# Fused attention on one core: K and V of the next step are projected ahead of the second probability block's transposes

### What is the reference?

```python
q = jnp.einsum('bsd,ed->bse', x, Wq).reshape(bsz, seqlen, HQ, D)    # HQ 32, D 128
k = jnp.einsum('bsd,ed->bse', x, Wk).reshape(bsz, seqlen, HK, D)    # HK 8
v = jnp.einsum('bsd,ed->bse', x, Wv).reshape(bsz, seqlen, HK, D)
q = _rope(_rmsnorm(q, q_norm_w), pos)
k = _rope(_rmsnorm(k, k_norm_w), pos)
k_all = jnp.concatenate([k_cache[block_table].reshape(bsz, L, HK, D), k], axis=1)   # 512 + 128 keys
v_all = jnp.concatenate([v_cache[block_table].reshape(bsz, L, HK, D), v], axis=1)
scores = jnp.einsum('bqhd,bkhd->bhqk', q, repeat(k_all)) * SCALE
scores = jnp.where(valid, scores, -1e+30)
o = jnp.einsum('bhqk,bkhd->bqhd', softmax(scores), repeat(v_all))
x = x + jnp.einsum('bse,de->bsd', o.reshape(bsz, seqlen, HQ * D), Wo)
```

### Which lines change?

In a turn that begins a next step, `project_kv()` comes directly after `score(0)` and ahead of `turn_probs(n - 1, q, 1)`; before, it came directly after it. Its operations and waits are the same, and no other engine's order is touched.

```diff
                 if is_turn(n, 1):
                     turn_row(4)
+                if begins:
+                    project_kv()
                 if ends:
                     turn_probs(n - 1, q, 1)
                 if is_turn(n, STEPS):
...
                 if is_turn(n, STEPS + 1):
                     last_rest(0)
                     last_main(1)
-                if begins:
-                    project_kv()
                 if outs:
                     project_out((0, 1))
```

### Where does the old version spend its time?

The page is one execution under the profiler, slowest core; times in us unless marked ns, Lnnn a source line. Parts: engine busy times, 40 slices in busy tenths (PEclk is TensorE's granted clock), DMA queues, the critical chain, the costliest instruction groups (busy, mean ns, idle before and its releaser), DMA issues.

```text
span 1224.4 us, 30626 instructions
## 1 busy us (share of the span) xinstructions
PE 1198.3 (98%) x6904; PEld 1035.8 (85%) x6904; DVE 989.8 (81%) x2203; ACT 783.0 (64%) x1638; POOL 833.0 (68%) x1263
## 2 busy tenths in 40 slices
PE   6989999999999999999999999999999999999988
PEld 4768888888888888888888888888888888888877
DVE  7755788888888888888888888888888888888757
ACT  5546666666666666666666666666666666666644
POOL 4217777777777777777777777777777777777640
PEclk9989999999999999999999999999999999999999
DMA  5332233322333323333233332333332333323413
GB/s 197 99 81 67 70 86 86 86 70 80 85 87 85 79 70 86 85 86 86 62 87 85 86 85 67 81 86 85 87 77 72 87 85 86 78 71 82 154 69 138
DMA packets 234856, 106.63 MB, mean 87 GB/s; under 512 B 152657, under 2 KB 218450, under 8 KB 234706
## 3 DMA queue, kind: packets, MB, share of 16 engines
q1 hardware_dynamic: 232960, 104.56, 32.4%
q10 hardware_dynamic: 1874, 1.82, 0.5%
HBM read 104.20 MB, written 35.65 MB: 114 GB/s over the span
## 4 chain that ended last, share of the span: by engine, by line
PE 90%; DVE 2%; ACT 1%; issue 1%; ACTq 0%; DVEq 0%
PE p_o L64 33%; PE scores L64 22%; PE p_q L64 21%; PE turned L757 11%; PE turned L831 2%; DVE scores L592 1%; PE scores L822 1%; DVE ML L546 0%; ACT MH L443 0%; DVE bias L598 0%; PE turned L64 0%; PE scores L782 0%; DVE wL L566 0%; ACT wH L419 0%; ACT prob L450 0%
## 5 line engine op out<-in xcount | busy, mean ns | idle before, releaser
L450 ACT ACTIVATE prob<-scores,bias,q_inv 128x640 f32<-128x640 f32 x256 | 227.1, 887 | 297.5 <-DVE bias L598 297.5
L546 DVE TENSOR_TENSOR ML<-turned,MH 128x512 fp32r<-128x512 f32 x320 | 220.6, 690 | 108.6 <-ACT MH L443 107.0
L592 DVE CUSTOM_DVE_ANT_0 scores<-scores,late 128x640 f32<-128x640 f32 x256 | 211.9, 828 | 42.5 <-PE scores L64 34.1
L330 POOL TENSOR_SCALAR prob<-prob,den_inv 128x640 f32<-128x640 f32 x256 | 206.7, 808 | 15.7 <-DVE den_inv L603 13.0
L443 ACT CAST MH<-turned 128x512 fp32r<-128x512 f32 x320 | 179.3, 583 | 23.6 <-PE turned L757 23.6
L757 PE MATMUL turned<-ident,prob 128*128 128x128 f32 x1280 | 191.5, 272 | 1.0 <-DVE ML L546 1.0
L757 PEld LDWEIGHTS turned<-ident,prob 128*128 128x128 f32 x1280 | 159.0, 140 | 28.0 <-DVE ML L546 1.8
L64 PE MATMUL p_q<-wH,xH 128*128 (+1 forms) x512 | 178.3, 348 | 0.5 <-ACT kv L471 0.5
L64 PE MATMUL p_q<-wH,xL 128*128 (+1 forms) x512 | 173.1, 338 | 0.0
L64 PE MATMUL p_q<-wL,xH 128*128 (+1 forms) x512 | 172.7, 337 | 0.0
L64 PE MATMUL scores<-kH,qH 128*128 128x320 f32 x512 | 169.7, 332 | 1.1 <-DVE qL L546 1.0
(11 more groups left out here) (257 smaller groups left out, 2857.2 us busy)
## 6 DMA issues: line engine op xcount, KB each, us to landing
gathered<-in_kv_cache SPq DMA_DIRECT2D x1024, 32.0 KB, 2.1
wr<-in_wall SPq DMA_DIRECT2D x63, 320.0 KB, 3.3
k_raw<-gathered SPq DMA_DIRECT2D x64, 256.0 KB, 3.1
v_raw<-gathered SPq DMA_DIRECT2D x64, 256.0 KB, 3.9
xTs<-in_mask SPq DMA_DIRECT2D x4, 1024.0 KB, 6.8
rotation<-in_mask SPq DMA_DIRECT2D x4, 1024.0 KB, 5.3
xTs<-in_xT SPq DMA_DIRECT2D x2, 1024.0 KB, 12.2
out<-acc SPq DMA_DIRECT2D x8, 256.0 KB, 2.9
```

What stands on the lines that cost most here:

```text
L330: done = Gp.tensor_scalar(prob[p][:, h, :], prob[p][:, h, :], den_inv[p][:, h:h + 1], 1.0, ALU.mult, ALU.mult)
L450: A.activation(prob[p][:, h, :].rearrange("p (a k) -> p a k", a=2), scores[h % 2][:, :, 0:HALF], ACT.Exp, bias=bias[p][:, h:h + 1], scale= ...
L546: return V.tensor_tensor(o, full, high.bitcast(FP32), ALU.subtract)
L592: V.tensor_tensor_reduce(out=s, in0=s, in1=late[:, :, :], scale=1.0, scalar=LOWEST, op0=ALU.subtract, op1=ALU.max, accum_out=row_max[:, h: ...
```

### What were the times without the change?

| | before |
|---|---|
| median of 2 runs | 1225.41 us (1225.14 to 1225.68) |
| profiled execution: time, span | 1226.18 us, 1224.4 us |
| granted TensorE clock, mean | 0.997 |
| PE busy | 1198.3 us (98%) |
| PE weight loads busy | 1035.8 us (85%) |
| DVE / ACT / POOL busy | 81% / 64% / 68% |
| chain that ended last | PE 90%, DVE 2%, ACT 1%, issue 1% |

### Did it help?

The edit cost 3.2% of the run time.

The changed kernel takes 1265.88 us (median of 2 runs, 1265.26 to 1266.51) against 1225.41 us: a ratio of 1.032, 95% interval 1.030 to 1.035. It is 40.5 us slower. The granted clock is 0.997 in both profiles and the number of instructions is the same, 30626.

The account below looks back on a forecast made before the run. TensorE was taken as the limit, busy 98% of the span. No gain or cost from the moved products, plus 62 x 0.13 = 8 us for the wait, gave 1233 us, range 1225.5 to 1241.

Parts of the forecast that it names:

- TensorE's new wait for the sums: K/V products wait for VectorE's reduction, which releases p_q; weights wanted at 618.07, reduction ends 618.16: 0.14 to 0.29 us delay.
- nothing is gained: K/V products done about 0.47 us earlier; ScalarE reads them only after its two probability casts, so nothing follows.
- later transposes are harmless: Second block's transposes end 1.43 us later, at about 620.2; ScalarE's first cast starts at 620.97, so no cost.
- 0.13 us per step for the wait: Weight-load delay before K/V, partly hidden by loading up to 0.14 us ahead; returns each step, 8 us over 62 steps.
- my upper bound of 0.27 us per step: Largest cost allowed for the K/V weight-load delay in each of 62 steps, giving 1242 us.
- strongest way to no change: Delayed load hidden behind the last score product, or only shortening the next step's low-halves wait; time stays 1225 us.

### Why was the prediction wrong?

I had forecast 1233 us, slower by 8 us, and measured were 1265.9, slower by 40.5. That the kernel would be slower, and that TensorE's new wait for the sums would be the reason, was right. The price of that wait was a third of what it is, and a second effect of it was missing; together the loss is five times the forecast.

**The main cause.** Moved ahead of the transposes, TensorE's K/V products stand right behind the scores and have to wait for VectorE's reduction of the squares, which reads the PSUM tile that they overwrite. With the squares kept in SBUF, so that K/V wait for ScalarE's earlier pass and not for that reduction, the changed order takes 1225.1 us, like the old order with the same edit (1224.9). So the wait is the root of all 40 us, and the order by itself neither costs nor brings anything.

**Right: nothing is gained.** I had said that K/V done earlier bring nothing, as ScalarE reads them in its own order. The changed order without the wait shows just that: K/V weights are loaded 0.47 us earlier (0.84 against 1.31 us behind the first score weights), ScalarE copies K/V at the same time, and the kernel takes 1225.1 us against 1224.9.

**Right: later transposes are harmless.** I had said that the second block's transposes, now behind K/V, still end before ScalarE casts their result. They do (in the changed kernel they are loaded from 620.34 to 620.80, the two casts start at 621.54), and without the wait the late transposes cost nothing.

**Wrong: 0.13 us per step for the wait.** It is 0.41. I had put the hand-over from VectorE's reduction to TensorE between 0.05 and 0.20 us, from two other pairs of engines and lines, which gave 0.14 to 0.29 us of delay, and had hidden up to 0.14 us of it behind the weight load. The hand-over to K/V is 0.34 us in nearly every step (at most 0.39). Before, the transposes in this place were loaded 0.09 us ahead of the reduction's end, so TensorE goes on 0.43 us later. Next to nothing of the lag stays hidden: counted from the start of the queries' low halves on VectorE (the last operands that the first scores of a step wait for), the output weights behind K/V and transposes are loaded after 3.56 us (median), against 3.16 and 3.14 in alternate steps before. With a bias that can't be held, old order and changed order differ by 25.4 us, 0.41 us per step. This term alone gives 1251 us, outside my range; even my upper bound of 0.27 us per step gave only 1242, which itself stood just outside the range that I named.

The trace of the changed kernel shows what the 0.34 us consist of. In TensorE's own sequence of instructions the wait for the sums ends 0.09 us after the reduction, a register operation of the K/V products' line starts at 0.15 us and takes 0.15 us, and the load follows at 0.34. When the transposes were made to wait for the same semaphore at the same place, the wait ended at 0.09 us too, but the load followed at 0.12, with the register operation only behind it. The K/V products differ from the transposes in that their weights' address moves with the step. In the old order the same register operation ran 0.15 us after the reduction as well, and the transposes' run time covered it. No run takes the register operation alone away, so that it makes up the 0.22 us between the two is read from the trace and not shown by experiment.

**Missing: the second push.** I took the rest of the step to shift as a whole. It does not. Counted from the queries' low halves, VectorE's row maximum of head 2, which hangs on TensorE's scores, starts 0.40 to 0.43 us later (8.55 us against 8.15 and 8.12). GpSimd's first normalisation, which comes after ScalarE's copy of K/V, stays where it was (9.27 and 9.10 us against 9.29 and 9.09). In the old order VectorE's bias of head 2, one element per partition, started 0.21 or 0.04 us ahead of that normalisation; now it starts 0.21 or 0.37 us behind it. It then lasts until the normalisation ends, 0.59 and 0.43 us in alternate steps instead of 0.24 and 0.16, and the exponentials, and through them the queries of the next step, wait for it. Writing the bias with one tensor input takes 13.8 us from the changed kernel: all 256 biases then last 0.21 us. So of the 40.5 us, 25 are the wait for the sums and some 15 the held bias.

VectorE's instruction is held by its second tensor in SBUF, not by being small: with a scalar per partition in its place it is never held, although GpSimd's operations still run beside it, and subtractions of one and the same kind take 1.22 us with two tensors in SBUF and at most 0.69 with one of them in PSUM. The Trainium skill, page SBUF — State Buffer, section Who interferes with whom, says that a VectorE instruction with two SBUF inputs contends with a GpSimd instruction that reads SBUF; this case's traces agree (0.59 us with two tensors, 0.21 us with one tensor and a scalar).

Holding GpSimd back until head 2's bias was written only moved the meeting: head 3's bias then took 0.40 us and ended with GpSimd's weight subtraction, and the time fell by 5.8 us, to 1260.1 us.

**Not seen: the strongest way to no change.** I had named as the strongest way to 1225 us that the lag is hidden behind the last score product or only shortens a later wait. With the wait in place nothing of the sort was seen; 1225 us needed the wait's removal.

**How it could have been read beforehand.** The step is a closed chain from the queries' low halves through TensorE's scores, VectorE's row maximum and bias and ScalarE's exponentials to the next low halves, although TensorE is busy 98% of the time. In the trace of before, the bias of head 2 started 0.04 or 0.21 us ahead of an operation of GpSimd, and the bias of head 1 already took 0.32 us in every other step and 0.16 in the rest. A delay of 0.41 us on one side exceeds both margins. The smaller delay of 0.20 us, with the old order and the extra wait on the transposes, exceeded only one: there the bias was held in 31 of 61 steps. The register operation between the semaphore and K/V, too, is in the trace of before, 0.15 us after the reduction and 0.15 us long.

### What carries over to other kernels?

When work moves ahead of what covered a wait, look at the whole hand-over: the end of the producer, the semaphore, and the register operations that the consumer has between the semaphore and its first product; here that is 0.34 us for products with moving addresses and 0.12 us for those with fixed ones. Then take the new delay through the next engines and look for places where VectorE and GpSimd pass each other closely, as a few hundredths of a microsecond decide who waits for whom. If a wait guards only a scratch result, put the result elsewhere before reordering, and ask what the reordering would bring once the wait is gone: here nothing.

### What did the runs show of the hardware?

An instruction of VectorE on 128x1 elements takes 0.16 us alone and 0.59 us when an 0.81 us operation of GpSimd on SBUF started 0.22 us ahead of it; the same product written with a scalar per partition takes 0.21 us in all of 256 executions, beside the same operations. The recorded starts don't decide the order to the last hundredth: in the run with the extra wait on the transposes, a bias that started 0.02 us after the normalisation took only 0.17 us, while one that started 0.17 us after it took 0.63:

```profile
618.18 0.80 POOL L330 TENSOR_SCALAR prob<-prob,den_inv 128x640 f32<-128x640 f32 x1
618.20 0.17 DVE L598 SCALAR_TENSOR_TENSOR bias<-row_max,q_inv 128x1 f32<-128x1 f32 x1
```

```profile
635.08 0.80 POOL L330 TENSOR_SCALAR prob<-prob,den_inv 128x640 f32<-128x640 f32 x1
635.25 0.63 DVE L598 SCALAR_TENSOR_TENSOR bias<-row_max,q_inv 128x1 f32<-128x1 f32 x1
```

GpSimd is held as well when VectorE has both of its tensors in SBUF. In the changed kernel GpSimd's normalisation of head 3 takes 1.24 and 1.31 us in alternate steps and VectorE's subtraction on the cached keys (`kL<-k_raw,kH`) 0.75 and 0.68; in the kernel before the normalisation takes 0.81 and the subtraction 1.23 and 1.16. That costs nothing here: GpSimd then sits idle for 1.7 us, and with the one-tensor bias in the old order one step has the normalisation at 1.35 us and the next at 0.81, while the steps are 16.94 and 16.93 us long.

TensorE's wait for the sums shows as "issue" and not under the reduction's name. Before K/V that is 14.4 us in 44 steps of the changed kernel and 24.3 us in 62 steps with the one-tensor bias, against 0.2 us in one step of the kernel before; ahead of the transposes that were made to wait it is 14.1 us in 63 cases.
